# Attention and grouped convolution on one core: evictions one slot earlier, the second layer behind scores 15, and the exponentials ahead of the copy

## The chip, the cores and the metric

The kernel runs on one core of one Trainium2 chip. The metric is the device time of one execution in microseconds (us), the median over several runs. The five engines run their own instruction streams and meet only at semaphores: TensorE (PE in the rows; PEld is its weight load), VectorE (DVE), ScalarE (ACT), GpSimd (POOL) and SyncE (SP, which only issues transfers here).

## The reference

The input `x` is 4 x 512 x 64 x 64 in float32. Layer 0 is attention over the 4096 pixels of an image with a residual, layer 1 a block-diagonal 1x1 convolution with a residual and a gelu:

```python
xf = x.reshape(b, c, n)
q = jnp.einsum('oc,bcn->bon', wq, xf) + bq[:, None]
k = jnp.einsum('oc,bcn->bon', wk, xf) + bk[:, None]
v = jnp.einsum('oc,bcn->bon', wv, xf) + bv[:, None]
energy = jnp.einsum('bci,bcj->bij', q, k)
attn = jax.nn.softmax(energy, axis=-1)
out = jnp.einsum('bcj,bij->bci', v, attn)
out = jnp.einsum('oc,bcn->bon', wo, out) + bo[:, None]
x = out.reshape(b, c, h, w) + x
# layer 1: four groups of 128 channels
out = jnp.einsum('bhwij,ijk->bhwik', xr, wc)
x = jax.nn.gelu(x + out, approximate=False)
```

## The kernel before

**Tiles and periods.** The queries of an image are cut into 8 chunks of 512, so there are 32 chunks in all, and the kernel spends one *period* `g` on each. The 4096 keys are cut into 16 *pairs* `p` of two tiles of 128. A period has 16 *slots*, one for each pair, and is software-pipelined: while the softmax and the product with V of chunk `g` run, the scores of chunk `g + 1` are computed, the projections of chunk `g + 8` are made (periods 0 to 23, the *projecting* periods; the 7 periods 24 to 30 have none), and the second layer of chunk `g - 1` is done near the end of the period (from period 1 on). Period 31 has no scores ahead of it.

**Precision.** float32 operands are split into a high and a low part, and a product is three matmuls (lo x hi, hi x lo, hi x hi) in `split_product`, lines 380 to 382. One tile of four of the product with V goes unsplit, as a slower float32 matmul (line 418, `odd_nat`).

**The order.** Nothing schedules the work but the order in which each engine's stream is written, with waits on semaphores. An engine that waits holds up everything behind it in its own stream. The names that the text uses:

- S(p): the scores of pair p for chunk g + 1 on PE, 6 matmuls into `s_ps`, which holds two pairs. S(p) waits until the running maximum has taken pair p - 2 out of it (`max_done`).
- V(p): the product of pair p with V for chunk g on PE, into `pv_ps`; in slot p + 1, behind S(p + 1).
- save(p): ACT copies S(p) to `s_sb` (line 600). max(p): DVE's running maximum over `s_ps` (line 848); it waits for save(p), and it is the first thing in DVE's slot p + 1.
- high(p): ACT's exponential that makes the high part, `even_hi` or `odd_hi` (lines 615, 617). There is one buffer for even and one for odd pairs, so high(p + 1) waits for V(p - 1): `act.wait_ge(pv_done, PAIRS * g + p - 1)` in `exp_hi`.
- whole(p): ACT's exponentials to `p_ps` and `odd_nat` (lines 626, 630). DVE then makes the low part and the running sum of each tile (lines 863, 871), which V(p) waits for.
- POOL subtracts the maximum from the saved scores (line 768), pair by pair, from the moment that `max_all` is there (line 638, `max_copy`). The time from one `max_copy` to the next is taken as a period in this text.
- Evictions: the projections V, K and Q of a projecting period share one PSUM bank, `w_ps`. ACT takes the high part out (lines 595, 587, 591) and DVE the low part (lines 839, 828, 833), before the next projection may start there (`v_lo_done`, `k_lo_done`, `q_lo_done`). The slot is set by `V_OUT_AT`, `K_OUT_AT` and `Q_OUT_AT`. On ACT an eviction stands at the end of the slot; on DVE it stands behind that slot's low parts and ahead of the next maximum.
- L0 to L3: the four channel groups of the second layer on PE (line 423 and three more matmuls each); ACT's gelu follows (line 634, with a table load). L0 and L3 write `w_ps`, L1 and L2 write `p_ps`. T: the transposes of the folded maximum (line 430). B: its broadcast (line 436), after which `max_copy` runs.

In a slot ACT has `exp_whole(p)`, `save(p)`, `exp_hi(p + 1)`, then splits of x and evictions. At the end of a period ACT has four gelus, `max_copy`, and a table load back to the exponential (line 688).

Of the kernel before, what the change touches and what calls it, by code (L numbers as in the profile page):

```python
# [5 lines left out]
def attention_conv_kernel(nc: bass.Bass, x: bass.AP, wq: bass.AP, bq: bass.AP, wk: bass.AP,  # L6
# [41 lines left out]
    with ctx:  # L48
# [138 lines left out]
        V_AT = 2  # L187
        V_OUT_AT = 6
        K_AT = {7: (0,), 8: (1, 2), 9: (3,)}
        K_OUT_AT = 10  # L190
        Q_AT = {11: (0,), 12: (1, 2), 13: (3,)}
        Q_OUT_AT = 14
        Y_LOAD_AT = 10
# [153 lines left out]
        def _(pe):  # L347
# [92 lines left out]
            def max_broadcast(m):  # L440
                pe.wait_ge(maxcol_done, m + 1)
                broadcast_column(maxb_ps, max_col).then_inc(maxb_ready, 1)
# [12 lines left out]
            def period(g, first=False, ahead=True, project=True, new_k=None, new_v=None):  # L455
                n = g + CHUNKS
                y = not first
                for p in range(PAIRS):
                    if p == LAST and y:
                        pe.wait_ge(xy_loaded[0], 16 * g)  # L460
                        pe.wait_ge(a_lo_done, g)
                        if project:
                            pe.wait_ge(q_lo_done, n + 1)
                        else:
                            pe.wait_ge(y_saved, START + CT * (g - 1))
                        layer2(0, g - 1, x_raw, y_ps[0])
                    if ahead:
# [10 lines left out]
                        scores(p, g + 1)  # L478
                    if 0 < p and (p < LAST or not ahead):
                        if p == 1 and y:  # L480
                            pe.wait_ge(a_done, g)
                        if new_v is not None and p % 2:
                            pe.wait_ge(v_loaded[p // 2], 48 * new_v)
                        values(p - 1, g)
# [18 lines left out]
                if not ahead:  # L503
                    values(LAST, g)
                if y:
                    pe.wait_ge(sums_done, TILES * (g + 1))
                    for c in (1, 2):
                        pe.wait_ge(xy_loaded[c], 16 * g)
                        layer2(c, g - 1, x_raw, y_ps[c])
                if ahead:  # L510
                    max_transpose(g + 1)
                if y:
                    pe.wait_ge(xy_loaded[3], 16 * g)
                    pe.wait_ge(y_saved, START + CT * (g - 1) + 1)
                    layer2(3, g - 1, x_raw, y_ps[3])
                if ahead:
                    max_broadcast(g + 1)
                sum_columns(g)
                if ahead:
                    if new_v is not None:  # L520
                        pe.wait_ge(v_loaded[CHUNKS - 1], 48 * new_v)
                    values(LAST - 1, g)
                sum_broadcast(g)
                if ahead:
                    values(LAST, g)

# [52 lines left out]
        def _(act):  # L579
# [68 lines left out]
            def period(g, first=False, ahead=True, project=True):  # L648
# [3 lines left out]
                for p in range(PAIRS):  # L652
                    exp_whole(p, g, first)
                    if p == LAST:
                        break
                    if ahead:
                        act.wait_ge(exps_done, TILES * g + tiles(p)[-1][0] + 1)
                        if p % 2:
                            act.wait_ge(expn_done, CHUNKS * g + p // 2 + 1)
                        save(p, g + 1)  # L660
                    exp_hi(p + 1, g, first)
                    if p == 0 and y:
# [20 lines left out]
                if y:  # L683
                    for c in range(CT):
                        layer2(c, g - 1, x_raw, y_ps[c])
                if ahead:
                    max_copy(g + 1)
                    act.activation(warm[:, :], ones[:, :], ACT.Exp)

# [103 lines left out]
        def _(dve):  # L793
# [102 lines left out]
            def period(g, first=False, ahead=True, project=True):  # L896
# [16 lines left out]
                split_total(g)  # L913
                total(g)
                if ahead:
                    max_columns(g + 1)
                reciprocal(g)
                normalise(g, first)
# [51 lines left out]
```

## Time and profile before

| what | value |
|---|---|
| runs | 2273.67 us median of 3 (2269.52 to 2275.05) |
| profiled execution | 2270.83 us, its span on the core 2269.0 us |
| granted TensorE clock, mean | 0.989 |
| PE busy | 2134.5 us, 94% |
| ACT busy | 1801.4 us, 79% |
| POOL busy | 1726.8 us, 76% |
| DVE busy | 1718.1 us, 76% |
| DMA | 182.41 MB, 80 GB/s over the span |

Busy is the time in which an engine executes something; a matmul's end is modelled, so 94% is not PE at its peak. A wait in brackets behind a row of the timeline, as `[2.25 <-DVE stage_lo L833]`, is the idle time of that engine just before the row, and what ended it.

### The profile page before, as it was taken

The page shows a single profiled execution, that of the slowest core. Times are in us where ns is not written, and L with a number is a line of the kernel's source. Part 1 is how long each engine was busy: PE and PEld are TensorE (multiplying, and loading weights), DVE is VectorE, ACT ScalarE, POOL GpSimd, SP SyncE. Part 2 cuts the span into 40 slices and gives each one's busy share as a digit, 9 for nine tenths or more (in the row PEclk, how much of TensorE's full clock was granted, in tenths as well). Part 3 has the DMA queues.
Part 4 walks back from the last instruction along what each step waited for, and adds up shares of the span by engine and source line. Part 5 has one row for each costly group of instructions (what it writes and reads, how often), then busy time and mean ns, then how long its engine had stood idle before and what let it go on. Part 6 is the DMA issues. An engine that isn't in the chain of part 4 may idle for free.

```text
span 2269.0 us, 32364 instructions
## 1 busy us (share of the span) xinstructions
PE 2134.5 (94%) x9260; PEld 1584.2 (70%) x9260; DVE 1718.1 (76%) x2354; ACT 1801.4 (79%) x2653; POOL 1726.8 (76%) x967
## 2 busy tenths in 40 slices
PE   7988999999999999999998999999999999999987
PEld 6867767777667777677776777776777666666653
DVE  3377778777778777778777787777787888888874
ACT  3477878878878878788877788788888888888885
POOL 3377777977778877779876688777788788888885
PEclk9998999999999999999999999999999999999999
DMA  4111221222442221211434212212233311111110
GB/s 172 56 55 57 73 91 46 81 82 92 137 131 72 83 82 65 92 67 60 135 109 135 90 48 82 82 65 91 77 116 120 102 47 47 46 46 46 46 56 37
DMA packets 109827, 182.41 MB, mean 80 GB/s; under 512 B 12624, under 2 KB 32080, under 8 KB 109776
## 3 DMA queue, kind: packets, MB, share of 16 engines
q1 hardware_dynamic: 109776, 181.72, 23.9%
q8 instruction: 34, 0.56, 0.1%
q14 instruction: 17, 0.14, 0.0%
HBM read 108.27 MB, written 73.40 MB: 80 GB/s over the span
## 4 chain that ended last, share of the span: by engine, by line
PE 46%; POOL 30%; issue 12%; ACT 7%; DVE 4%; ACTq 0%; POOLq 0%; DMA 0%; DVEq 0%; SPq 0%
POOL s_sb L768 19%; PE s_ps L380 5%; PE s_ps L381 5%; PE s_ps L382 5%; PE pv_ps L418 4%; POOL nat_sum L756 3%; POOL s_sb L765 3%; PE w_ps L382 3%; PE w_ps L380 3%; PE pv_ps L380 3%; PE w_ps L381 3%; PE pv_ps L381 3%; PE pv_ps L382 3%; PE p_ps L423 2%; PE w_ps L423 2%
## 5 line engine op out<-in xcount | busy, mean ns | idle before, releaser
L768 POOL TENSOR_TENSOR s_sb<-s_sb,max_all 128x1024 f32<-128x1024 f32 x480 | 1149.7, 2417 | 0.0
L848 DVE TENSOR_TENSOR max_sb<-s_ps,max_sb 128x1024 f32<-128x1024 f32 x480 | 585.0, 1219 | 133.4 <-ACT s_sb L600 128.0
L600 ACT ACTIVATE s_sb<-s_ps 128x1024 f32<-128x1024 f32 x512 | 525.7, 1027 | 196.1 <-PE s_ps L382 151.7
L380 PE MATMUL s_ps<-q_hi,k_lo 128*128 128x512 f32 x1024 | 473.2, 462 | 21.5 <-DVE max_sb L845 8.0
L871 DVE TENSOR_TENSOR sum_sb<-p_ps,sum_sb 128x512 f32<-128x512 f32 x704 | 479.5, 681 | 0.0
L626 ACT ACTIVATE p_ps<-s_sb 128x512 f32<-128x512 f32 x768 | 436.2, 592 | 1.8 <-DVE sum_sb L871 1.6
L756 POOL TENSOR_TENSOR nat_sum<-odd_nat,nat_sum 128x512 f32<-128x512 f32 x224 | 294.2, 1313 | 164.8 <-ACT odd_nat L630 164.8
L863 DVE TENSOR_TENSOR even_lo<-p_ps,even_hi 128x512 fp32r<-128x512 f32 x512 | 350.9, 685 | 88.8 <-ACT p_ps L626 87.0
L381 PE MATMUL s_ps<-q_lo,k_hi 128*128 128x512 f32 x1024 | 405.1, 396 | 0.0
L382 PE MATMUL s_ps<-q_hi,k_hi 128*128 128x512 f32 x1024 | 404.9, 395 | 0.0
L765 POOL TENSOR_TENSOR s_sb<-s_sb,max_all 128x512 f32<-128x512 f32 x64 | 80.7, 1282 | 286.2 <-ACT max_all L638 286.2
L380 PEld LDWEIGHTS s_ps<-q_hi,k_lo 128*128 128x128 f32 x1024 | 194.4, 190 | 128.5 <-DVE max_sb L848 50.3
L418 PE MATMUL pv_ps<-odd_nat,v_nat 128*128 128x512 f32 x512 | 262.5, 594 | 3.4 <-ACT odd_nat L630 3.4
L615 ACT ACTIVATE even_hi<-s_sb 128x1024 fp32r<-128x1024 f32 x224 | 235.7, 1052 | 11.0 <-PE pv_ps L382 10.8
L381 PEld LDWEIGHTS s_ps<-q_lo,k_hi 128*128 128x128 f32 x1024 | 194.6, 190 | 59.8 <-issue 28.8
L630 ACT ACTIVATE odd_nat<-s_sb 128x512 f32<-128x512 f32 x256 | 160.3, 626 | 91.3 <-POOL nat_sum L756 78.5
L382 PEld LDWEIGHTS s_ps<-q_hi,k_hi 128*128 128x128 f32 x1024 | 193.9, 189 | 43.9
L380 PE MATMUL pv_ps<-even_hi,v_lo 128*128 128x512 f32 x512 | 206.6, 404 | 10.2 <-DVE even_lo L863 10.2
L381 PE MATMUL pv_ps<-even_lo,v_hi 128*128 128x512 f32 x512 | 200.8, 392 | 0.0
L382 PE MATMUL pv_ps<-even_hi,v_hi 128*128 128x512 f32 x512 | 200.6, 392 | 0.0
L863 DVE TENSOR_TENSOR odd_lo<-p_ps,odd_hi 128x512 fp32r<-128x512 f32 x256 | 174.4, 681 | 0.3 <-ACT p_ps L626 0.3
L617 ACT ACTIVATE odd_hi<-s_sb 128x512 fp32r<-128x512 f32 x256 | 160.1, 625 | 12.9 <-PE pv_ps L418 10.7
(124 smaller groups left out, 3216.4 us busy)
## 6 DMA issues: line engine op xcount, KB each, us to landing
x_raw<-in_x_dram SPq DMA_DIRECT2D x220, 256.0 KB, 3.7
out_dram<-x_raw SPq DMA_DIRECT2D x124, 256.0 KB, 3.5
s_sb<-in_x_dram SPq DMA_DIRECT2D x9, 1024.0 KB, 8.0
q_hi_scratch<-stage_hi SPq DMA_DIRECT2D x31, 256.0 KB, 2.0
q_lo_scratch<-stage_lo SPq DMA_DIRECT2D x31, 256.0 KB, 2.3
q_hi<-q_hi_scratch SPq DMA_DIRECT2D x31, 256.0 KB, 3.2
q_lo<-q_lo_scratch SPq DMA_DIRECT2D x31, 256.0 KB, 3.5
k_hi_scratch<-stage_hi SPq DMA_DIRECT2D x24, 256.0 KB, 2.0
```

The costliest lines, as they stand in the source:

```text
L380: pe.matmul(o, a_lo, b_hi, start=start, stop=False)
L381: pe.matmul(o, a_hi, b_lo, start=False, stop=False)
L382: return pe.matmul(o, a_hi, b_hi, start=False, stop=stop)
L418: mm = pe.matmul(pv_ps[:, :], v_nat[:, p // 2, :], odd_nat[:, :], start=False, stop=(p == LAST))
L600: act.activation(s_sb[:, p, :, :], s_ps[:, p % 2, :, :], ACT.Copy).then_inc(s_saved, 1)
L615: act.activation(even_hi[:, :, :], s_sb[:, p, :, :], ACT.Exp)
L626: act.activation(p_ps[:, i % 2, :], s_sb[:, p, h, :], ACT.Exp).then_inc(exps_done, 1)
L756: pool.tensor_tensor(nat_sum[:, :], odd_nat[:, :], nat_sum[:, :], ALU.add)\
L768: pool.tensor_tensor(s_sb[:, p, :, :], s_sb[:, p, :, :], max_all[:, None, :].broadcast_to([P, 2, QC]), ALU.subtract)\
L848: dve.tensor_tensor(max_sb[:, :, :], s_ps[:, p % 2, :, :], max_sb[:, :, :], ALU.max)\
L863: dve.tensor_tensor(lo, p_ps[:, i % 2, :], hi.bitcast(fp32), ALU.subtract)\
L871: dve.tensor_tensor(sum_sb[:, i % 2, :], p_ps[:, i % 2, :], sum_sb[:, i % 2, :], ALU.add).then_inc(sums_done, 1)
```

## The change

Five edits in the order of the streams; no instruction is added or removed:

1. The evictions of V, K and Q stand in slots 5, 9 and 13 and no longer in 6, 10 and 14. On SP the spills of them move with them; the loads of x for the second layer (slot 10) thereby come behind the spill of K, where they came ahead of it.
2. On PE, S(15) and V(14) come ahead of L0, which came ahead of S(15); V(14) stood behind B.
3. T comes ahead of L1 and L2; B ahead of L3.
4. On ACT, high(p + 1) comes ahead of save(p) in every slot, and `max_copy` ahead of the last gelu.
5. On DVE, the maximum's columns come ahead of the last addition of the sum.

```diff
--- before.py
+++ after.py
@@ -185,11 +185,11 @@
         SETUP_STEPS = 3 + CT + 1
         LOADS2 = 2 + CT
         V_AT = 2
-        V_OUT_AT = 6
+        V_OUT_AT = 5
         K_AT = {7: (0,), 8: (1, 2), 9: (3,)}
-        K_OUT_AT = 10
+        K_OUT_AT = 9
         Q_AT = {11: (0,), 12: (1, 2), 13: (3,)}
-        Q_OUT_AT = 14
+        Q_OUT_AT = 13
         Y_LOAD_AT = 10
         A_AT = 3
         XS_AT = 5
@@ -456,14 +456,6 @@
                 n = g + CHUNKS
                 y = not first
                 for p in range(PAIRS):
-                    if p == LAST and y:
-                        pe.wait_ge(xy_loaded[0], 16 * g)
-                        pe.wait_ge(a_lo_done, g)
-                        if project:
-                            pe.wait_ge(q_lo_done, n + 1)
-                        else:
-                            pe.wait_ge(y_saved, START + CT * (g - 1))
-                        layer2(0, g - 1, x_raw, y_ps[0])
                     if ahead:
                         if p == 0:
                             pe.wait_ge(q_loaded, 32 * (g + 1))
@@ -476,7 +468,7 @@
                         if new_k is not None and p % 2 == 0:
                             pe.wait_ge(k_loaded[p // 2], 32 * new_k)
                         scores(p, g + 1)
-                    if 0 < p and (p < LAST or not ahead):
+                    if p:
                         if p == 1 and y:
                             pe.wait_ge(a_done, g)
                         if new_v is not None and p % 2:
@@ -503,26 +495,30 @@
                 if not ahead:
                     values(LAST, g)
                 if y:
+                    pe.wait_ge(xy_loaded[0], 16 * g)
+                    pe.wait_ge(a_lo_done, g)
+                    if project:
+                        pe.wait_ge(q_lo_done, n + 1)
+                    else:
+                        pe.wait_ge(y_saved, START + CT * (g - 1))
+                    layer2(0, g - 1, x_raw, y_ps[0])
+                if ahead:
+                    max_transpose(g + 1)
+                if y:
                     pe.wait_ge(sums_done, TILES * (g + 1))
                     for c in (1, 2):
                         pe.wait_ge(xy_loaded[c], 16 * g)
                         layer2(c, g - 1, x_raw, y_ps[c])
                 if ahead:
-                    max_transpose(g + 1)
+                    max_broadcast(g + 1)
                 if y:
                     pe.wait_ge(xy_loaded[3], 16 * g)
                     pe.wait_ge(y_saved, START + CT * (g - 1) + 1)
                     layer2(3, g - 1, x_raw, y_ps[3])
-                if ahead:
-                    max_broadcast(g + 1)
                 sum_columns(g)
                 if ahead:
-                    if new_v is not None:
-                        pe.wait_ge(v_loaded[CHUNKS - 1], 48 * new_v)
-                    values(LAST - 1, g)
+                    values(LAST, g)
                 sum_broadcast(g)
-                if ahead:
-                    values(LAST, g)
 
             for n in range(CHUNKS):
                 if n:
@@ -653,12 +649,12 @@
                     exp_whole(p, g, first)
                     if p == LAST:
                         break
+                    exp_hi(p + 1, g, first)
                     if ahead:
                         act.wait_ge(exps_done, TILES * g + tiles(p)[-1][0] + 1)
                         if p % 2:
                             act.wait_ge(expn_done, CHUNKS * g + p // 2 + 1)
                         save(p, g + 1)
-                    exp_hi(p + 1, g, first)
                     if p == 0 and y:
                         split_a(g - 1)
                     if project and V_AT <= p < V_AT + CT:
@@ -681,10 +677,13 @@
                     act.wait_ge(expn_done, CHUNKS * (g + 1))
                     save(LAST, g + 1)
                 if y:
-                    for c in range(CT):
+                    for c in range(CT - 1):
                         layer2(c, g - 1, x_raw, y_ps[c])
                 if ahead:
                     max_copy(g + 1)
+                if y:
+                    layer2(CT - 1, g - 1, x_raw, y_ps[CT - 1])
+                if ahead:
                     act.activation(warm[:, :], ones[:, :], ACT.Exp)
 
             act.wait_ge(b_loaded, 16 * 3)
@@ -911,9 +910,9 @@
                     running_max(LAST, g + 1)
                     fold_max(g + 1)
                 split_total(g)
-                total(g)
                 if ahead:
                     max_columns(g + 1)
+                total(g)
                 reciprocal(g)
                 normalise(g, first)
 
```

ACT's stream in slots 13 and 14 (shown from the first period, where no register work stands between): before, `s_sb<-s_ps` is save(13), `even_hi` high(14), `p_ps` whole(14), then save(14), high(15) and the eviction of Q.

```order
L600 ACTIVATE s_sb<-s_ps 128x1024
L615 ACTIVATE even_hi<-s_sb 128x1024
L626 ACTIVATE p_ps<-s_sb 128x512 x2
L600 ACTIVATE s_sb<-s_ps 128x1024
L617 ACTIVATE odd_hi<-s_sb 128x512
L591 ACTIVATE stage_hi<-w_ps,bq_c 128x512
```

The same stretch after the change, from high(14):

```order
L611 ACTIVATE even_hi<-s_sb 128x1024
L596 ACTIVATE s_sb<-s_ps 128x1024
L587 ACTIVATE stage_hi<-w_ps,bq_c 128x512
L622 ACTIVATE p_ps<-s_sb 128x512 x2
L613 ACTIVATE odd_hi<-s_sb 128x512
L596 ACTIVATE s_sb<-s_ps 128x1024
```

Each save stands behind the next pair's high part, and the eviction of Q stands behind an even high part and ahead of whole(14).

PE's stream at the end of a period with a second layer, before (`w_ps<-x_raw` is L0 and later L3, `p_ps<-x_raw` L1, `max_sb` T, `max_col` B, `even_hi` V(14), `rsum_col` the broadcast of the sum):

```order
L418 MATMUL pv_ps<-odd_nat,v_nat 128x512
...
L423 MATMUL w_ps<-x_raw,M_sb 128x512
...
L380 MATMUL s_ps<-q_hi,k_lo 128x512
...
L423 MATMUL p_ps<-x_raw,M_sb 128x512
...
L430 MATMUL s_ps<-ident,max_sb 128x128 x4
...
L436 MATMUL s_ps<-ident,max_col 128x128 x4
L447 MATMUL s_ps<-ones,sum_sb 128x1 x4
...
L380 MATMUL pv_ps<-even_hi,v_lo 128x512
...
L436 MATMUL s_ps<-ident,rsum_col 128x128 x4
```

and after:

```order
L418 MATMUL pv_ps<-odd_nat,v_nat 128x512
...
L380 MATMUL s_ps<-q_hi,k_lo 128x512
...
L380 MATMUL pv_ps<-even_hi,v_lo 128x512
...
L423 MATMUL w_ps<-x_raw,M_sb 128x512
...
L430 MATMUL s_ps<-ident,max_sb 128x128 x4
...
L436 MATMUL s_ps<-ident,max_col 128x128 x4
...
L447 MATMUL s_ps<-ones,sum_sb 128x1 x4
...
L436 MATMUL s_ps<-ident,rsum_col 128x128 x4
```

S(15) and V(14) have come ahead of L0, T ahead of L1 and L2, and L3 (not shown) stands between B and the columns of the sum.

ACT's stream at the turn of a period, after the change: the last gelu stands behind `max_all`, with the table load behind it.

```order
L630 ACTIVATE x_raw<-p_ps,y_bias 128x512
...
L634 ACTIVATE max_all<-s_ps 128x512
...
L630 ACTIVATE x_raw<-w_ps,y_bias 128x512
L687 ACT_TABLE_LOAD
L687 ACTIVATE warm<-ones 128x1
```

Before, the two gelu rows stood together ahead of `max_all`, and the table load right behind it.

## Rows read from the trace of the kernel before

**Rows 1.** Waits of PE: line, what it waited for, us in total, times, longest.

```profile
PE w_ps L423 <- DVE stage_lo L833: 51.8, 23, 2.3
PE w_ps L380 <- POOL xs_lo L740: 10.8, 19, 0.6
PEld s_ps L430 <- DVE max_sb L853: 15.5, 25, 5.3
```

**Rows 2.** `max_copy` in two stretches: durations in ns, first and last start in us.

```profile
L638 ACT ACTIVATE max_all<-s_ps x3: 597/597/597, 262.1 to 399.3; 128x512 f32<-128x512 f32 x3
L638 ACT ACTIVATE max_all<-s_ps x3: 597/597/597, 1839.9 to 1958.2; 128x512 f32<-128x512 f32 x3
```

**Rows 3.** Timeline of PE, projecting period 12, from slot 9 on: start, us, row.

```profile
989.49 0.39 PE L382 MATMUL pv_ps<-even_hi,v_hi 128*128 128x512 f32 x1
...
993.56 0.40 PE L381 MATMUL s_ps<-q_lo,k_hi 128*128 128x512 f32 x1
...
1003.71 0.39 PE L382 MATMUL pv_ps<-even_hi,v_hi 128*128 128x512 f32 x1
...
1009.97 1.10 PE L423 MATMUL w_ps<-x_raw,M_sb 128*128 128x512 f32 x2 [2.25 <-DVE stage_lo L833]
...
1016.25 0.66 PE L430 MATMUL s_ps<-ident,max_sb 128*128 128x128 f32 x4
```

**Rows 4.** Timeline of ACT in the same period.

```profile
994.14 0.67 ACT L587 ACTIVATE stage_hi<-w_ps,bk_c 128x512 fp32r<-128x512 f32 x1
...
1002.78 1.03 ACT L600 ACTIVATE s_sb<-s_ps 128x1024 f32<-128x1024 f32 x1 [1.02 <-PE s_ps L382]
1004.22 1.06 ACT L615 ACTIVATE even_hi<-s_sb 128x1024 fp32r<-128x1024 f32 x1 [0.41 <-PE pv_ps L382]
1005.18 1.10 ACT L626 ACTIVATE p_ps<-s_sb 128x512 f32<-128x512 f32 x2
```

**Rows 5.** Timeline of DVE in the same period.

```profile
994.84 0.75 DVE L828 SCALAR_TENSOR_TENSOR stage_lo<-w_ps,bk_c,stage_hi 128x512 fp32r<-128x512 f32 x1 [0.42 <-ACT stage_hi L587]
995.51 1.21 DVE L848 TENSOR_TENSOR max_sb<-s_ps,max_sb 128x1024 f32<-128x1024 f32 x1
...
997.84 1.22 DVE L848 TENSOR_TENSOR max_sb<-s_ps,max_sb 128x1024 f32<-128x1024 f32 x1
...
1001.36 1.22 DVE L848 TENSOR_TENSOR max_sb<-s_ps,max_sb 128x1024 f32<-128x1024 f32 x1
...
1014.24 1.23 DVE L848 TENSOR_TENSOR max_sb<-s_ps,max_sb 128x1024 f32<-128x1024 f32 x1 [2.09 <-ACT s_sb L600]
1015.50 0.69 DVE L853 TENSOR_TENSOR max_sb<-max_sb 128x512 f32<-128x512 f32 x1
```

**Rows 6.** Timeline around the turn into period 12: PE and ACT.

```profile
948.16 1.02 PE L423 MATMUL w_ps<-x_raw,M_sb 128*128 128x512 f32 x2
...
949.73 1.12 PE L436 MATMUL s_ps<-ident,max_col 128*128 128x128 f32 x8
949.93 0.69 ACT L634 ACTIVATE x_raw<-w_ps,y_bias 128x512 f32<-128x512 f32 x1 [1.14 <-PE w_ps L382]
...
950.88 0.60 ACT L638 ACTIVATE max_all<-s_ps 128x512 f32<-128x512 f32 x1 [0.27 <-PE s_ps L436]
...
951.49 1.28 ACT L688 ACT_TABLE_LOAD   x1
...
953.16 0.63 ACT L608 ACTIVATE even_hi<-s_sb 128x512 fp32r<-128x512 f32 x1 [0.17 <-PE pv_ps L382]
```

**Rows 7.** Timeline of PE in period 25, which projects nothing.

```profile
1855.37 0.50 PE L380 MATMUL s_ps<-q_hi,k_lo 128*128 128x512 f32 x1 [0.48 <-DVE max_sb L848]
1855.71 0.40 PE L381 MATMUL s_ps<-q_lo,k_hi 128*128 128x512 f32 x1
...
1870.95 0.40 PE L381 MATMUL s_ps<-q_lo,k_hi 128*128 128x512 f32 x1
...
1873.24 0.39 PE L382 MATMUL pv_ps<-even_hi,v_hi 128*128 128x512 f32 x1
...
1876.91 0.40 PE L381 MATMUL s_ps<-q_lo,k_hi 128*128 128x512 f32 x1
```

## The prediction

> **What bounds the kernel now.** I read the waits of PE first. In a projecting period PE's largest wait is the one in front of L0, and it is the same each time: 51.8 us in 23 waits for DVE's low part of Q, 2.25 us in each of periods 1 to 23 [rows 1, 3]. The second is 10.8 us in 19 waits, 0.57 us each, ahead of a projection [rows 1]. The trace names POOL's split of x there, but the code has two waits at that place, and the other is `v_lo_done`, the eviction of V. I take it for that one. Then the distances of `max_copy`: 137.2 us for two projecting periods, so 68.6 us each, and 118.3 us for two periods without projections, 59.15 us each [rows 2]. Last the timelines. In the projecting periods ACT waits for PE: save(13) waited 1.02 us for S(13), and high(14) 0.41 us for V(12) [rows 4]. PE sets the pace there, so its waits are the period's surplus. Without projections two slots take 1876.91 - 1870.95 = 5.96 us, and PE's waits for the maximum appear at 0.48 us [rows 7].
>
> All of what follows is a sum of waits on PE, since no instruction is added or removed.
>
> **Edit 1 and 2, what they remove.** Q's eviction one slot earlier, and S(15) and V(14) ahead of L0, take away the 2.25 us in front of L0: by then Q is out of `w_ps` for a whole slot. V's eviction in slot 5 takes away the 0.57 us. A matmul that starts after a wait is followed by the next after 1855.71 - 1855.37 = 0.34 us [rows 7], where running ones follow at 0.23; so each wait that goes gives back a further 0.1. Together 3.1 us in each of 23 periods, 71 us. That is the case for the change, and if nothing else moved the profiled 2271 us would become 2200.
>
> **Edit 4, what it adds.** save(p) now stands behind high(p + 1), which waits for V(p - 1). V(p - 1) comes behind S(p) on PE, so the copy that could start at the end of S(p) starts only after V(p - 1) and an exponential more. What is queued behind it is max(p) on DVE, and S(p + 2) on PE waits for that. The chain from the end of V(p - 1): ACT starts 0.12 us later (1003.71 + 0.39 = 1004.10, then 1004.22), an even high part takes 0.96 us to the next start, the copy 1.03 us [rows 3, 4], ACT to DVE 0.03 us (994.14 + 0.67, then 994.84), the maximum 1.22 us, DVE to PE 0.06 us (1015.50 + 0.69 = 1016.19, then T at 1016.25) [rows 3 to 5]. Sum 3.42 us.
>
> *Slots with an eviction.* All three evictions now stand in odd slots, behind an even high part and the copy, and DVE's part of them stands ahead of the maximum in DVE's stream. For K in slot 9 the chain gets longer by ACT's 0.67 us, 0.03 us over to DVE and DVE's 0.67 us (995.51 - 994.84) [rows 4, 5], less 0.10 by which ACT's instructions overlap (1.06 against 0.96). So 3.42 + 0.67 + 0.03 + 0.67 - 0.10 = 4.69 us, and the second matmul of S(11) follows 0.34 later: 5.03 us after the end of V(8). PE's own work between the same two points, where nothing made it wait, is 993.56 - (989.49 + 0.39) = 3.68 us [rows 3]. S(11) comes 1.3 us late. In slot 13 PE has the same work, so S(15) is 1.3 us late as well. In slot 5 ACT has a split of x more and PE a projection of V more; I take 1.3 there too. The sum is 3.9 us. Bounds: nothing, if PE were so late for other reasons that the chain hides, and 1.5 us each. I take 1.3, since every link is a row. Nothing hides it: PE has nothing else in its stream ahead of S(p + 2), although V(p + 1) could run.
>
> *Slots without work for projections.* There the chain is 3.42 us. PE from the second matmul of an odd S to the end of the even V behind it takes 1873.24 + 0.39 - 1870.95 = 2.68 us [rows 7]. Two slots then cannot be shorter than 2.68 + 3.42 + 0.34 = 6.44 us, against 5.96 now. In projecting periods PE's work alone is that long or longer, so nothing is lost there beyond the evictions. In the 7 periods 24 to 30 there are 6.5 such pairs of slots from S(2) to S(15): 6.5 x 0.48 = 3.1 us. About 1 us of that is lost already, in early waits like the 0.48 us in rows 7, so 2 us.
>
> **Edit 2 and 3, the end of the period.** S(15) waits for max(13). From the start of max(13) DVE needs: an even slot, 1001.36 - 997.84 = 3.52 us; an odd one, 997.84 - 995.51 = 2.33 us; the last maximum up to the fold, 1015.50 - 1014.24 = 1.26 us; the fold 0.69 us; over to PE 0.06 us [rows 5]. That is 7.86 us to T, and 6.58 us counted from the start of S(15), which is 1.28 us after that of the maximum. PE has in that time S(15) and V(14), 0.34 + 2.68 = 3.02 us less the overlap of 0.16 [rows 7], and L0, 949.73 - 948.16 = 1.57 us [rows 6]: 4.43 us. PE waits 2.15 us in front of T, with L1 and L2 ready behind it; before, L1 and L2 stood ahead of T and covered this chain. T's weight load waited 0.6 us before (15.5 us in 25) [rows 1], about half of it idle time of PE too. I take +1.8 us per projecting period; 0 and 2.2 are the ends. Without projections PE lost time at this place already, ahead of L1, and I take +1.
>
> **Edit 4 and 3, the turn.** The last gelu now stands behind `max_copy` and waits for L3, which PE starts only when B is issued. L3 takes 1.57 us, the gelu 0.69, the table load 1.28 [rows 6]. Before, the first exponential of the next period started 953.16 - 950.88 = 2.28 us after `max_copy`. After, it is L3's 1.57 + 0.69 + 1.28 + the warm-up of 0.2, about 3.8 us. The exponentials of pair 0, DVE's low parts behind them and S(2) form one chain, so up to 1.5 us reach PE; PE's own order is 0.2 longer here (L3 for V(14)) and takes part of it. Between 0 and 1.5 I take 1.0. The table load ends 0.02 us after its 1.28 with the next instruction starting, as the 950.88 + 0.60 and 951.49 of its own start show [rows 6].
>
> Beside that row stands the Trainium skill (ScalarE: Activation LUTs, What ACT_TABLE_LOAD costs), which puts a switch at 1.28 us for the load and a drain of 1.38 us more. The row has the load's 1.28 and no gap of 1.38 ahead of it. By the Trainium skill's figure each of 30 turns would cost 1.4 us more, an estimate of 41 us; by the row nothing.
>
> **The moved transfers.** The loads of x for the second layer come behind K's spill on SP, a few slots ahead of L0. The last of the loads of x for projecting waits for a store that is some 2.5 us later, and V's projection stands in slot 2, 12 us into the period. I count both at nothing.
>
> **Edit 5** shortens DVE's way to B by an addition, 0.7 us, and B stands behind L1 and L2 anyway. Nothing.
>
> **The sum.** A projecting period: -2.35 - 0.75 + 3.9 + 1.8 + 1.0 = +3.6 us; I take the 0.57 us wait at 0.75, since two such restarts go there. Times 23: +83 us. A period without projections: 2 + 1 + 1 = +4 us, times 7: +28 us. Period 0 has the evictions and no gain at L0, and the last one the longer turn: +4 us. Together +115 us on the profiled 2270.8 us (span 2269.0 us): 2386 us. The median of the runs is 2.9 us above that execution, well inside what I can tell. I predict 2386.
>
> **The rivals.**
>
> *All prices, as above* (0.62): 2386 us, between 2340 and 2425 as the three sizes (1.3, 1.8, 1.0) are off by a third.
>
> *Only the evictions and the pace* (0.22): the wait at T and the turn hide, because ACT and DVE come to the end of a period ahead of PE. Then 23 x 0.8 = 18, 7 x 2 = 14 and 2 more: 2305 us. Against it stands that DVE is held at max(13) by Q's eviction, just ahead of the end.
>
> *The copy is never late* (0.09), the other side: ACT finds V(p - 1) finished when it comes to high(p + 1), since some other wait holds PE, and the chain to S(p + 2) stays under PE's own 3.68 us. Then S(7), S(11) and S(15) do not wait, the removed waits are kept, and 2200 us (with the turn's 1 us, 2230) come out. Without projections ACT does run behind PE today, which speaks for it. But V(12)'s end released high(14) with ACT idle 0.41 us [rows 4]. It decides at 3.68 us: the chain would have to lose 1.0 us of its 4.69.
>
> *No net effect* (0.04): L0 finds another wait of the same 2.25 us, for the last low part of `a` or for x, and the copy's delay is hidden: 2271.
>
> *A switch of tables costs more than its row once it heads the chain* (0.03): an engine that has to run empty behind the last gelu before it loads would lengthen 30 turns by a gelu's 0.69 us and more [rows 6], 20 us and up; 2406 us or above. The rows show no such gap today. This is the drain of the Trainium skill (ScalarE: Activation LUTs, What ACT_TABLE_LOAD costs), at its figure some 2427 us, an estimate.
>
> Chances: faster by over 0.3% 0.09, within 0.3% 0.04, slower 0.87; 0.3% is about what a measurement of this kernel can tell from no change. The range 2300 to 2425 holds the first case with its bounds and the second.
>
> **What the changed kernel's profile would show.** L0's wait for `stage_lo` and the one ahead of K's projection are gone. PE waits for `max_sb` L847 about 1.3 us at S(7), S(11) and S(15) of each projecting period, so some 23 x 3.9 = 90 us and more with the other periods. T waits about 2 us for the fold. The period between `max_copy` rows is 72.2 us in projecting periods and about 63 us in the others. I would be wrong if S(11) starts without a wait, or if T does.

## The result and the profile after

The change made the kernel slower: 2376.97 us in the median of 4 runs (2372.20 to 2379.97) against 2271.60 for the kernel before on the same chip (2268.35 to 2275.05), a ratio of 1.0462 with a 95% interval of 1.0436 to 1.0487. The forecast was 2386 us, within 2300 to 2425. The profiled span is 2373.9 us, 104.9 us more than before.

The busy times of the engines, and PE's largest waits (us in total, times, longest):

```profile
PE 2138.8 (90%) x9260; PEld 1576.0 (66%) x9260; DVE 1699.7 (72%) x2354; ACT 1784.1 (75%) x2653; POOL 1725.3 (73%) x967
```

```profile
PE s_ps L380 <- DVE max_sb L847: 99.0, 115, 1.2
PE s_ps L430 <- DVE max_sb L852: 63.1, 32, 3.6
PE s_ps L380 <- DVE max_sb L844: 23.3, 30, 1.1
```

PE is busy for 2138.8 us, 4 more than before, and the other engines for less than before. What grew is PE's idle time. The two waits at the head of [rows 1] are gone. In their place PE waits for the maximum ahead of scores (99.0 us) and for its fold ahead of T (63.1 us). On ACT the releasers have changed sides. These are the waits of ACT before, and then after:

```profile
ACT s_sb L600 <- PE s_ps L382: 151.7, 101, 5.4
ACT even_hi L615 <- PE pv_ps L382: 10.8, 27, 0.5
```

```profile
ACT even_hi L611 <- PE pv_ps L382: 134.1, 179, 1.6
ACT odd_hi L613 <- PE pv_ps L418: 89.0, 145, 0.9
ACT s_sb L596 <- PE s_ps L382: 20.0, 17, 5.5
```

Before, ACT waited for scores to copy, and the high part behind the copy rarely waited. After, ACT waits for V(p - 1) at the high part, and the copy stands behind it.

PE's wait at S(2) in projecting period 12 before, and then after the change its waits at S(2), S(7), S(11), S(15) and T (the number in brackets):

```profile
959.93 0.50 PE L380 MATMUL s_ps<-q_hi,k_lo 128*128 128x512 f32 x1 [0.26 <-DVE max_sb L845]
```

```profile
995.83 0.50 PE L380 MATMUL s_ps<-q_hi,k_lo 128*128 128x512 f32 x1 [0.76 <-DVE max_sb L844]
...
1015.11 0.50 PE L380 MATMUL s_ps<-q_hi,k_lo 128*128 128x512 f32 x1 [1.19 <-DVE max_sb L847]
...
1030.58 0.50 PE L380 MATMUL s_ps<-q_hi,k_lo 128*128 128x512 f32 x1 [1.02 <-DVE max_sb L847]
...
1046.04 0.50 PE L380 MATMUL s_ps<-q_hi,k_lo 128*128 128x512 f32 x1 [1.02 <-DVE max_sb L847]
...
1052.62 0.66 PE L430 MATMUL s_ps<-ident,max_sb 128*128 128x128 f32 x4 [1.98 <-DVE max_sb L852]
```

How S(11) came to be late, on ACT and then on DVE:

```profile
1026.06 1.06 ACT L611 ACTIVATE even_hi<-s_sb 128x1024 fp32r<-128x1024 f32 x1 [1.55 <-PE pv_ps L382]
1027.03 1.01 ACT L596 ACTIVATE s_sb<-s_ps 128x1024 f32<-128x1024 f32 x1
1027.93 0.68 ACT L583 ACTIVATE stage_hi<-w_ps,bk_c 128x512 fp32r<-128x512 f32 x1
```

```profile
1028.65 0.75 DVE L827 SCALAR_TENSOR_TENSOR stage_lo<-w_ps,bk_c,stage_hi 128x512 fp32r<-128x512 f32 x1 [2.46 <-ACT stage_hi L583]
1029.31 1.21 DVE L847 TENSOR_TENSOR max_sb<-s_ps,max_sb 128x1024 f32<-128x1024 f32 x1
```

V(8) releases high(10); the copy, the eviction, DVE's low part and the maximum follow without a gap. The last matmul of V(8) and the second of S(11) on PE:

```profile
1025.56 0.39 PE L382 MATMUL pv_ps<-even_hi,v_hi 128*128 128x512 f32 x1
...
1030.92 0.39 PE L381 MATMUL s_ps<-q_lo,k_hi 128*128 128x512 f32 x1
```

V(8) ends at 1025.56 + 0.39 = 1025.95, and S(11) starts 4.63 us later, at 1030.58. The forecast's chain had 4.69. The second matmul comes 4.97 us after V(8), where the forecast had 5.03 and the kernel before 3.68: S(11) is 1.29 us late.

The turn into the period on ACT, beside [rows 6]:

```profile
985.63 0.60 ACT L634 ACTIVATE max_all<-s_ps 128x512 f32<-128x512 f32 x1 [0.20 <-PE s_ps L436]
987.18 0.69 ACT L630 ACTIVATE x_raw<-w_ps,y_bias 128x512 f32<-128x512 f32 x1 [0.96 <-PE w_ps L382]
987.89 1.28 ACT L687 ACT_TABLE_LOAD   x1
989.18 0.20 ACT L687 ACTIVATE warm<-ones 128x1 f32<-128x1 f32 x1
989.29 0.61 ACT L604 ACTIVATE even_hi<-s_sb 128x512 fp32r<-128x512 f32 x1
```

The first exponential comes 3.66 us after `max_copy`, where it came after 2.28.

How a whole period adds up: from one `max_copy` to the next, the length, then PE's busy time, then the other engines', the granted clock, and the transfers. Period 12 before, and after:

```profile
950.88:1019.46 68.58, 65.40 (x290) 48.87 (x289) 53.44 (x73) 56.24 (x84) 53.96 (x30) 1.00 0.22 76
```

```profile
985.63:1057.33 71.70, 65.55 (x289) 48.85 (x288) 52.75 (x73) 55.77 (x84) 53.90 (x30) 1.00 0.22 72
```

PE's idle time went from 68.58 - 65.40 = 3.18 us to 6.15, and its busy time by 0.15. The period is 3.1 us longer. In a period without projections every second S waits, and T:

```profile
2139.54 0.50 PE L380 MATMUL s_ps<-q_hi,k_lo 128*128 128x512 f32 x1 [0.50 <-DVE max_sb L847]
2145.96 0.50 PE L380 MATMUL s_ps<-q_hi,k_lo 128*128 128x512 f32 x1 [0.48 <-DVE max_sb L847]
...
2168.32 0.66 PE L430 MATMUL s_ps<-ident,max_sb 128*128 128x128 f32 x4 [1.99 <-DVE max_sb L852]
```

Two slots take 2145.96 - 2139.54 = 6.42 us; the forecast's shortest was 6.44, against 5.96 before.

### The profile page after: what moved, and what is told of

The parts are those of the page before. It is cut to its first block, busy times and chain, and to the rows that moved or that the text cites. A ratio compares the mean times of both kernels' runs of the same rounds, so it can differ in the third digit from the quotient of the medians.

```text
span 2373.9 us, 32364 instructions
## 1 busy us (share of the span) xinstructions
PE 2138.8 (90%) x9260; PEld 1576.0 (66%) x9260; DVE 1699.7 (72%) x2354; ACT 1784.1 (75%) x2653; POOL 1725.3 (73%) x967
## 4 chain that ended last, share of the span: by engine, by line
PE 60%; DVE 15%; issue 13%; ACT 9%; POOL 2%; ACTq 1%; DVEq 1%; DMA 0%; POOLq 0%; SPq 0%
PE s_ps L380 7%; DVE max_sb L847 7%; PE s_ps L381 6%; PE s_ps L382 6%; PE pv_ps L418 5%; PE pv_ps L380 5%; PE pv_ps L382 5%; PE pv_ps L381 5%; ACT s_sb L596 4%; PE w_ps L398 3%; PE s_ps L436 2%; PE w_ps L380 2%; PE p_ps L423 2%; PE w_ps L382 2%; DVE even_lo L862 2%
## 5 line engine op out<-in xcount | busy, mean ns | idle before, releaser
L380 PE MATMUL s_ps<-q_hi,k_lo 128*128 128x512 f32 x1024 | 437.9, 428 | 127.5 <-DVE max_sb L847 99.0
L596 ACT ACTIVATE s_sb<-s_ps 128x1024 f32<-128x1024 f32 x512 | 518.1, 1012 | 23.5 <-PE s_ps L382 20.0
```

What stands on the lines that cost most here:

```text
L380: pe.matmul(o, a_lo, b_hi, start=start, stop=False)
L596: act.activation(s_sb[:, p, :, :], s_ps[:, p % 2, :, :], ACT.Copy).then_inc(s_saved, 1)
```

## The experiments

Twelve kernels. Each time is a median, and each ratio is to the kernel before on the same chip, with its 95% interval. The theory is the prediction's: the copy behind the high part starts a chain that PE waits for.

One thing has to be known to read these times: in most of these kernels the granted TensorE clock falls to its lower level for a short stretch of some periods, and a period with one such fall is 1.5 to 1.7 us longer, although PE's waits in it are the same (rows in the last section). How often that happens differs from kernel to kernel. So the table gives periods at full clock (the median distance of the `max_copy` rows in the profiled execution, in us), and in how many periods the clock fell. Where the text reckons with falls, it is an estimate: their number times what one cost in that trace. Of the projecting periods, 2 to 15 and 17 to 23 are counted; at the start of period 16 PE has another wait of 3.8 us and more.

| kernel | projecting, full clock | clock fell, of 21 | no projections, full clock |
|---|---|---|---|
| before | 68.57 | 3 | 59.19 |
| the whole change | 71.73 | 1 | 63.10 (fell in 3 of 7) |
| undone: the copy ahead again | 69.39 | 14 | 59.43 |
| undone: evictions in 6, 10, 14 | 70.43 | 16 | none (fell in 7 of 7: 64.74) |
| undone: the end of the period | 70.78 | 13 | 61.94 |
| the change, DVE's part behind the maximum | 69.47 | 14 | none (fell in 7 of 7: 64.75) |
| alone: the high part ahead | 70.13 (one period) | 20 | 61.93 |
| alone: the end of the period | 67.89 | 5 | 59.41 |
| alone: the three slots | 69.16 | 12 | 59.23 |
| alone: V's slot 5 | 69.45 | 13 | 59.20 |
| alone: Q's slot 13 | 67.99 | 4 | 59.18 |
| alone: DVE's order, old slots | 69.10 | 10 | 59.19 |
| slots 5, 10, 13 and DVE's order | 67.01 | 0 | 59.20 |
| the same with the changed end | 67.27 | 0 | 59.43 |

### One part of the change undone

**The copy ahead of the high part again.**

```diff
-                    exp_hi(p + 1, g, first)
                     if ahead:
...
                         save(p, g + 1)
+                    exp_hi(p + 1, g, first)
```

> The changed kernel with the copy of the scores ahead of the next high part again; evictions and the end of the period stay changed. Theory of the chain (S(p+2) waits for the maximum, which waits for the copy behind an exponential, and in slots 5, 9, 13 for DVE's low part as well): the copy's 1.03 us leave the chain, the waits of S(7), S(11), S(15) fall from 1.0 to 1.2 us each to about 0.4, the periods without projections come back by 2 us, the wait at T stays near 2 us; about 2315 us. Rival, evictions alone (the place of DVE's low part makes the waits, whatever ACT's order): only the periods without projections gain, about 2363 us. Rival, end of the period (T and the turn carry the loss): no more than 10 us gained, about 2368 us.

2311.82 us, 1.0174 (1.0157 to 1.0191), near the 2315 expected. The order of two instructions on ACT is worth 65 us, the largest part of the loss. In periods without projections it gives back 3.7 of the 3.9 us, in projecting ones 2.3 us at full clock; the clock, which now fell in 14 of 21, took back part of that. The waits did not fall to 0.4 us each: in period 12 S(7) waits 0.63 us, and S(11) and S(15) don't wait. That the time was met is in part luck.

**The evictions back in slots 6, 10 and 14.**

```diff
-        V_OUT_AT = 5
+        V_OUT_AT = 6
...
-        K_OUT_AT = 9
+        K_OUT_AT = 10
...
-        Q_OUT_AT = 13
+        Q_OUT_AT = 14
```

> The changed kernel with the evictions back in slots 6, 10 and 14. Theory of the chain: the exponential ahead of the copy is an odd one there (0.53 us for 0.96), but copy and low part still stand on the chain: S(8) and S(12) wait 0.6 to 0.9 us, and max(14), late behind Q's low part, makes T wait about 3 us instead of 2; the waits move and their sum stays, 2377 us within 12. Rival, evictions alone: the three waits of the early slots vanish, about 2300 us. Rival, end of the period: about 2377 us too.

2379.97 us, 1.0467 (1.0448 to 1.0486): no gain, as expected, but not for the reason given. PE's largest waits are now

```profile
PE s_ps L430 <- DVE max_sb L852: 71.4, 32, 4.4
PE s_ps L380 <- DVE max_sb L847: 25.9, 69, 1.1
```

S waits 73 us less and T 8 us more. The waits for evictions that come back (8.5, 6.6 and 5.8 us) don't make up for that, so the sum of the waits did not stay. At full clock a projecting period is 1.3 us shorter, 30 us in 23. The clock takes as much: it fell in 16 of 21 projecting periods and in 7 of 7 others, where it fell in 1 and 3 with the whole change, 19 periods more at about 1.63 us, 31 us. The time was met by luck.

**The end of the period as before**, on PE, ACT and DVE (edits 2, 3 and 5 undone, and of edit 4 the place of `max_copy`); on ACT:

```diff
-                    for c in range(CT - 1):
+                    for c in range(CT):
                         layer2(c, g - 1, x_raw, y_ps[c])
                 if ahead:
                     max_copy(g + 1)
-                if y:
-                    layer2(CT - 1, g - 1, x_raw, y_ps[CT - 1])
-                if ahead:
```

> The changed kernel with the end of the period as before: L0 ahead of S(15), V(14) behind B, T behind L1 and L2, B behind L3, all gelus ahead of max_copy; evictions and high parts first stay changed. Theory of the chain: S(7) and S(11) still wait 1.0 to 1.2 us, S(15) is covered by L0, T's wait goes but L1 waits some 2.4 us for the last running sum, the turn gets 0.5 us back: about 1.1 us gained per period, 2345 us. Rival, end of the period: 2.5 us gained in each of 30 periods and S(15)'s wait besides, about 2290 us. Rival, evictions alone: 2350 us.

2362.61 us, 1.0403 (1.0386 to 1.0420), a miss by 18 us: only 14 us come back. At full clock it is 0.95 us in a projecting period and 1.16 in the others, some 30 us; the clock fell in 12 projecting periods more and in 3 others fewer, 14 us. PE then waits for the sums ahead of L1 instead of for the fold ahead of T, and at the scores nearly as long as with the whole change:

```profile
PE s_ps L380 <- DVE max_sb L848: 84.2, 92, 1.7
PE p_ps L423 <- DVE sum_sb L871: 69.7, 30, 2.6
```

**DVE's part of an eviction behind the next maximum.** The three calls leave their place behind the low parts and stand in the following slot:

```diff
                     if p and ahead:
                         running_max(p - 1, g + 1)
+                    if project and p == V_OUT_AT + 1:
+                        new_values(n, w_ps, stage_hi[:, 0:SPLIT * P], stage_lo[:, 0:SPLIT * P])
...
-                    if project and p == V_OUT_AT:
-                        new_values(n, w_ps, stage_hi[:, 0:SPLIT * P], stage_lo[:, 0:SPLIT * P])
```

> The changed kernel with DVE's low parts of V, K and Q behind the next running maximum in its stream instead of ahead of it; nothing else. Theory of the chain: DVE's 0.67 us and ACT's eviction of 0.57 us leave the chain to S(p+2), which falls from 4.7 to 3.4 us, below PE's own 3.7: the waits of S(7), S(11), S(15) go to about 0.1 us, T's wait grows by the 0.67 us; about 2.5 us gained in each of 24 periods, 2316 us. Rival, end of the period: 2370 us. If the high parts ahead of the copy alone made the waits, they stay and the time is 2377 us.

2352.15 us, 1.0350 (1.0333 to 1.0368), a miss by 36 us. The mechanism for S did what was expected: the waits for the running maximum fall from 99.0 us to

```profile
PE s_ps L380 <- DVE max_sb L847: 21.6, 43, 1.1
```

At full clock a projecting period is 2.26 us shorter, where 61/24 = 2.54 were expected; that is 7 us of the miss. The rest is the clock: it fell in 13 projecting periods and 4 others more than with the whole change, 17 periods at about 1.64 us, 28 us.

### One part of the change alone, on the kernel before

**The high part ahead of the copy.**

```diff
+                    exp_hi(p + 1, g, first)
                     if ahead:
...
                         save(p, g + 1)
-                    exp_hi(p + 1, g, first)
```

> The kernel before with the high part ahead of the copy on ACT and nothing else. Theory of the chain: the periods without projections lose 2 us each; in the projecting ones L0 waits 0.95 us longer for Q, K's projection and S(8) about 1 us, S(12) 0.9 us: 2.9 us lost in each of 24 periods; about 2353 us. Rival, evictions alone: the order of ACT matters only in the periods without projections, about 2286 us. Rival, end of the period: 2272 us.

2358.21 us, 1.0376 (1.0358 to 1.0393): alone it costs 86 us, near the 2353 expected. In projecting periods the delay comes out where PE waited already, ahead of L0, now 3.2 us each time, against [rows 1]:

```profile
PE w_ps L423 <- DVE stage_lo L833: 72.8, 23, 3.2
PE s_ps L380 <- DVE max_sb L848: 25.9, 69, 1.1
```

The other delays expected in a projecting period, about 1 us each at K's projection, S(8) and S(12), did not come: in period 12 the first two waits are 0.33 and 0.17 us and the third is none. In their place the clock fell in 20 of 21 projecting periods, 17 more than before, about 26 of the 86 us. Here too the time was met by luck.

**The end of the period.** What "the end of the period as before" took back, put into the kernel before; on PE:

```diff
-                    if p == LAST and y:
...
-                        layer2(0, g - 1, x_raw, y_ps[0])
...
+                    layer2(0, g - 1, x_raw, y_ps[0])
+                if ahead:
+                    max_transpose(g + 1)
```

> The kernel before with the end of the period alone changed (S(15) and V(14) ahead of L0, T ahead of L1 and L2, B ahead of L3, max_copy ahead of the last gelu, the columns of the maximum ahead of the last sum). Theory of the chain: L0's wait of 2.35 us goes, T waits 2.1 us instead of 0.4, the turn costs 0.5 us; the periods without projections lose 1 to 1.5 us each: 2280 us. Rival, end of the period: the loss is here, 2340 us or more.

2260.05 us, 0.9944 (0.9927 to 0.9960), a miss in sign: a small gain. T does wait, 60.3 us in 32, but L0 no longer does, and one more thing happens that no wait shows. Period 12:

```profile
941.80:1009.70 67.90, 64.94 (x290) 49.11 (x289) 53.41 (x73) 56.34 (x83) 53.95 (x30) 1.00 0.23 76
```

PE's idle time is 2.96 us (3.18 before) and its busy time 64.94 us (65.40), for the same instructions in another order. That half microsecond was in no term.

**The three slots.**

```diff
-        V_OUT_AT = 6
+        V_OUT_AT = 5
...
-        K_OUT_AT = 10
+        K_OUT_AT = 9
...
-        Q_OUT_AT = 14
+        Q_OUT_AT = 13
```

> The kernel before with the evictions in slots 5, 9 and 13 and nothing else. Theory of the chain: L0 finds Q out of the bank (2.35 us gained), K's projection finds V out (0.75), S(7) and S(11) wait about 0.4 us, S(15) is covered by L0: about 2.3 us gained in each of 23 periods, 2218 us. Rival, evictions alone: the waits of 1.0 to 1.2 us come with the slots, 3.2 us lost for 3.1 gained, about 2275 us.

2301.07 us, 1.0122 (1.0105 to 1.0139), the largest miss. With the old order on ACT the earlier slots alone lose. PE's largest waits are now

```profile
PE p_ps L423 <- DVE sum_sb L871: 50.4, 30, 1.9
PE s_ps L380 <- DVE max_sb L848: 47.5, 39, 1.9
```

in place of [rows 1]: S(7), and L1, which waits for the last running sum. At full clock that is 0.6 us more in a projecting period; the clock, which fell in 9 periods more, adds some 14 us. Three more kernels took the slots apart.

**V's slot 5 alone.**

```diff
-        V_OUT_AT = 6
+        V_OUT_AT = 5
```

> The kernel before with V's eviction alone in slot 5. The theory: ACT is late in slot 5 on its own account (odd_nat of pair 5 waits for POOL, two splits of x), so V's eviction there keeps DVE from max(5) and S(7) waits 1.9 us, as with all three slots moved; 0.57 us ahead of K's projection is saved. So +1.3 us in 23 periods, about 2300 us, and all of the loss of the three moved slots is V's. The rival, which is the prediction's price for the evictions taken alone (PE's 0.57 us wait goes, and S(7) has room): 2255 us.

2307.42 us, 1.0153 (1.0135 to 1.0172), with 2300 expected: 0.9 us more in a projecting period at full clock, and the clock fell in 10 periods more. In slot 5 ACT is late already, since `odd_nat` waits for POOL, and the eviction stands behind that, a copy, a high part and a split of x. DVE, PE and ACT in that slot:

```profile
992.67 0.56 DVE L839 TENSOR_TENSOR stage_lo<-w_ps,stage_hi 128x384 fp32r<-128x384 f32 x1 [3.77 <-ACT stage_nat L596]
993.15 1.22 DVE L848 TENSOR_TENSOR max_sb<-s_ps,max_sb 128x1024 f32<-128x1024 f32 x1
```

```profile
994.42 0.50 PE L380 MATMUL s_ps<-q_hi,k_lo 128*128 128x512 f32 x1 [1.85 <-DVE max_sb L848]
```

```profile
988.79 0.63 ACT L630 ACTIVATE odd_nat<-s_sb 128x512 f32<-128x512 f32 x1 [1.55 <-POOL nat_sum L756]
```

DVE stands idle 3.77 us ahead of V's low part, while max(5), whose copy began at 989.54, waits behind it. S(7) is late by 1.85 us for the 0.57 saved at K's projection.

**Q's slot 13 alone.**

```diff
-        Q_OUT_AT = 14
+        Q_OUT_AT = 13
```

> The kernel before with Q's eviction alone in slot 13. The theory: L0's wait of 2.25 us goes, but Q's low part now stands ahead of max(13), and the running sums come later by as much, so that L1 waits 1.9 us for the last of them: -0.4 us in 23 periods, about 2262 us. The rival: the 2.35 us at L0 go and nothing takes their place, 2217 us.

2259.29 us, 0.9937 (0.9921 to 0.9954). L0's 2.25 us are gone, and L1 waits 1.9 us in their place:

```profile
PE p_ps L423 <- DVE sum_sb L871: 50.3, 30, 1.9
```

So the largest wait of [rows 1] was worth 0.6 us a period (68.57 to 67.99 at full clock): the running sums, one wait behind it, were nearly as late.

**DVE's order alone, old slots.** The three calls move as above, in the kernel before.

```diff
+                    if project and p == Q_OUT_AT + 1:
+                        queries(n, w_ps[:, :], stage_hi[:, :], stage_lo[:, :])
...
-                    if project and p == Q_OUT_AT:
-                        queries(n, w_ps[:, :], stage_hi[:, :], stage_lo[:, :])
```

> The kernel before with its slots 6, 10 and 14, and DVE's part of the three evictions behind the next running maximum. The theory: the gain of the kernel with slots 5, 10, 13 and this order needs the earlier slots as well; here L0's wait of 2.25 us and the 0.57 us ahead of K's projection grow by the maximum's 1.2 us each, while S(8), S(12) and S(16) were not waited for before: +2.4 us in 23 periods, 2325 us. The rival: it is the order on DVE alone that frees the maximum, whatever the slot: 2225 us.

2289.80 us, 1.0071 (1.0054 to 1.0088), a miss by 35 us. No gain without the earlier slots, but 15 us of loss and not the 50 of 2325 us:

```profile
PE w_ps L423 <- DVE stage_lo L833: 57.6, 23, 2.5
PE w_ps L380 <- DVE stage_lo L839: 28.5, 23, 1.3
```

L0 waits 0.25 us longer and K's projection 0.7, not 1.2 each: the maximum filled time in which DVE idled for the eviction. The second row also bears on a reading of the prediction, that the wait ahead of K's projection, which stood under POOL's name in [rows 1], was V's eviction. It grows here with V's low part, and it is gone with V's slot 5 alone, where POOL's work is the same: the reading was right.

**Slots 5, 10 and 13, and DVE's order**, on the kernel before: the diff just above, and

```diff
-        V_OUT_AT = 6
+        V_OUT_AT = 5
...
-        Q_OUT_AT = 14
+        Q_OUT_AT = 13
```

> The kernel before with V evicted in slot 5 and Q in slot 13, K's eviction where it was (10), and DVE's low parts behind the next running maximum in its stream. Theory of the chain: both waits of PE go (2.35 and 0.75 us in each of 23 periods) and no S waits longer, since neither the copy nor a low part stands on the chain: 2200 us. Rival, evictions alone: 2235 us or more, as the early evictions still hold the maximum.

2225.41 us, 0.9795 (0.9779 to 0.9811), faster than both kernels, but a miss by 25 us: a projecting period is 1.6 us shorter at full clock, where 3.1 were expected. In period 13

```profile
995.40:1062.50 67.10, 65.52 (x290) 49.03 (x289) 53.22 (x73) 56.21 (x84) 54.02 (x30) 1.00 0.22 78
```

PE idles 1.58 us, of which L1's wait for the sums is 0.75. K's eviction stands in slot 10 here and in 9 with the three slots alone; what K's slot is worth by itself was not run.

**The same with the changed end of the period.** To the two diffs above comes that of the end, on DVE:

```diff
-                total(g)
                 if ahead:
                     max_columns(g + 1)
+                total(g)
```

> The kernel before with slots 5, 10, 13, DVE's low parts behind the next running maximum, and the changed end of the period. The theory: the end of the period alone gave -0.7 us in a projecting period, and the 0.75 us that L1 still waits for the sums is covered when V(14) and L0 stand ahead: 2225 - 16 = 2209 us. The rival: PE has no other waits left that the 2 us at T could overlap, so they come out in full, +1.3 us in 23 periods: 2255 us.

2238.06 us, 0.9839 (0.9823 to 0.9856), a miss by 29 us: 13 us behind the run above (10 by the ratios), so the end of the period is no gain where L0 has no wait to lose. L1's wait is gone, and T's has come in its place:

```profile
PE s_ps L430 <- DVE max_sb L852: 41.4, 32, 2.7
```

## Why the prediction was right, and where its terms were off

The time, its sign and the two waits that carry it came out as forecast. Term by term, in period 12:

- *What is removed*, -3.1 us: the waits for Q and V are gone. But the terms are no gain by themselves: at full clock Q's slot alone gave 0.6 us, and V's alone lost 0.9. The prediction set them off against new waits one by one. In the runs DVE's one stream delivers the low part, the sums and the fold in turn, and when one wait went, PE met the next: 1.9 us for the sums behind Q's 2.25.
- *Slots with an eviction*, +3.9: counted as the forecast counts, from the end of V to the second matmul of S, S(11) and S(15) are 4.97 - 3.68 = 1.29 us late each, and S(7) 5.33 - 3.88 = 1.45: 4.0 us. The waits in brackets, idle time alone, are 1.19 + 1.02 + 1.02 = 3.23 us of it. The chain was right (4.63 against 4.69 us).
- *T*, +1.8: it waits 1.98 us (forecast 2.15). Before, its weight load waited 0.42 us in this period; the 0.6 of the forecast is a mean with one wait of 5.3 us in it.
- *The turn*, +1.0: ACT needs 3.66 us (forecast 3.8), and PE's wait at S(2) grows from 0.26 to 0.76, 0.5 us. This was mis-sized by half, and it is most of the forecast's excess; the rest of the delay was covered.
- *The period*: +3.1 us against +3.6; over all periods at full clock 71.73 - 68.57 = 3.2.
- *Periods without projections*, +4: 63.10 - 59.19 = 3.9. In one such period S's waits from S(4) on give 2.9 us where they gave 0.9 (forecast +2), S(2)'s gives 0.5 more (the turn, forecast +1), and T waits 1.99 where L1 waited 1.04 (forecast +1). But these 2 + 1 + 1 aren't independent: the end of the period alone costs 0.2 us there (59.41 us), the order on ACT alone 2.7. With the end of the period alone T waits 1.42 us, 0.4 more than L1 did, so a good half of what the prediction booked on T comes only with the high part ahead.
- *The ends and the total*: summed over the trace, periods 1 to 23 take 67.5 us more (forecast 83), 24 to 30 take 32.2 (forecast 28; 4.9 of it is the clock, which fell in three of them), and the ends 5.2 (forecast 4). That makes the span's 104.9.
- *The moved transfers*, 0: after the change PE waits for no load of x. At the start of period 16 one wait is 5.3 us instead of 3.8; the profile shows nothing that ended it.

No term held the clock, and it was luck that this kernel needed none: the clock fell in 4 of the periods counted here and in 3 before. With the evictions back it fell in 23, and with DVE's part behind the maximum in 21, though PE idles less in both.

The rival with only the evictions and the pace (2305 us) fell with T's 1.98 us. The one in which the copy is never late fell in the row of high(10), idle 1.55 us for V(8). That L0 would find another wait of 2.25 us fell too: it finds none. So did the drain: gelu ends at 987.18 + 0.69 = 987.87 and the table load starts at 987.89, at the head of the chain. The Trainium skill (ScalarE: Activation LUTs, What ACT_TABLE_LOAD costs) puts 1.28 us of load and a drain of 1.38 us on a switch; this trace shows the first and no gap for the second.

The working's weakness is adding. The parts alone cost 86 us (the order on ACT), 29 (the slots) and -12 (the end), 103 in all against 105 together, which looks like a sum and isn't one. Undoing them one by one gives back 65, -3 and 14. The clock has a share in these figures. At full clock the parts alone cost 1.56 (from one period), 0.59 and -0.68 us in a projecting period, 1.5 in all, where the whole change costs 3.2; undoing them gives back 2.3, 1.3 and 0.95, 4.6 in all. A part is worth what it is only beside the others: the slots cost 0.6 us a period with the old order on ACT and the old end, and 1.3 with the new ones.

## What to carry to other kernels

In streams with fixed order, ask what stands behind an instruction that waits: moving a copy behind an operation with a late input delays everyone who waits for the copy, here all scores two pairs on. The largest wait in a profile is worth only its distance to the next late one in the same chain; Q's 2.25 us gave 0.6 by itself. An eviction can go earlier if the other engine's half of it doesn't stand in front of work on the critical path. And two variants are compared by periods at the same granted clock before a difference is put down to their order.

## What the runs showed of the hardware

The granted TensorE clock falls behind some of these waits, which no term held. In the kernel with DVE's parts behind the maximum T waited 2.26 us in period 11 and 2.25 in period 12. This is PE ahead of that wait's end and behind it, first in period 11, then in period 12 (stretch, length, PE busy, ..., granted clock, transfers):

```profile
963.00:965.70 2.70, 0.48 (x3) 0.04 (x1) 2.67 (x5) 1.61 (x2) 0.00 (x0) 1.00 0.07 28
965.70:969.50 3.80, 3.76 (x16) 2.54 (x17) 1.87 (x3) 0.69 (x1) 0.00 (x0) 1.00 0.56 187
```

```profile
1032.50:1035.20 2.70, 0.46 (x2) 0.03 (x1) 2.67 (x5) 1.59 (x2) 0.00 (x0) 1.00 0.08 30
1035.20:1039.00 3.80, 3.78 (x10) 2.46 (x11) 1.86 (x3) 0.00 (x1) 0.00 (x0) 0.56 0.59 185
```

PE had been busy 0.48 and 0.46 of 2.70 us. In period 11 the clock stayed at full; in period 12 it was 0.56 of full over 3.80 us, so mostly at the lower of its two levels, 1.2 GHz, and 10 of PE's matmuls fall in that stretch in place of 16. The whole periods, from one `max_copy` to the next:

```profile
901.00:970.45 69.45, 65.89 (x289) 48.76 (x288) 52.79 (x73) 55.58 (x84) 53.96 (x30) 1.00 0.22 75
970.45:1041.55 71.10, 67.54 (x289) 49.66 (x288) 52.81 (x73) 55.56 (x83) 53.96 (x30) 0.98 0.22 73
```

PE idles 3.56 us in both, and the second takes 1.65 us more for the same matmuls. That is the price of one fall, and the two periods belong to one run of one kernel. In the changed kernel, seven periods without projections give the same:

```profile
1852.60:2046.80 194.20, 176.68 (x698) 123.25 (x697) 152.92 (x210) 154.96 (x225) 146.82 (x78) 0.97 0.13 43
2046.80:2299.20 252.40, 228.99 (x929) 160.97 (x929) 203.88 (x280) 206.59 (x300) 195.69 (x104) 1.00 0.12 39
```

The first three, at a mean clock of 0.97, took 64.7 us each, the next four, at full clock, 63.1. T waited 1.96 to 2.00 us in all of them. Over the span the mean clock is 0.991 with the change, between 0.975 and 0.989 with the other changed kernels, and 0.992 with the two fastest. Why one wait lowers the clock and another as long doesn't stays open.

The Trainium skill (TensorE: Matmul & The Clock Gate, HAM oscillation — how this bites in real kernels) tells of a loop in which a wait of PE in each round lowers the clock for the work behind it; the row at 0.56 is such a stretch, and the one of period 11 at 1.00 shows that not each wait does it.
